# Six column orders for the aggregations of a graph network

### What does this kernel compute?

```python
def _gcn_layer(x, adj, W, b):
    support = jnp.einsum('bnf,fh->bnh', x, W)
    return jnp.einsum('bnm,bmh->bnh', adj, support) + b
x = relu(_gcn_layer(batch_graph, adj, W1, b1))
x = relu(_gcn_layer(x, adj, W2, b2))
out = _gcn_layer(x, adj, W3, b3)
return _layernorm(x_in + out)
```

### Which lines change?

The loop's aggregations go through the new function for five graphs in six. It reads the moving operand and writes PSUM through a rearranged access pattern: the 512 columns are cut in `parts` equal parts, and runs of `run` neighbouring columns are taken from the parts by turns. With (2, 4) the columns go 0 to 3, 256 to 259, 4 to 7, 260 to 263, and so on. Moving operand and PSUM use the same pattern, so every column's sum lands where it did. The first graph's aggregation, outside the loop, is untouched.

```diff
+            COLUMN_ORDERS = [None, (2, 4), (2, 2), (2, 32), (2, 16), (4, 4)]
+
+            def in_order(row, parts, run):
+
+                return row.rearrange("p (h q e) -> p q h e", h=parts, e=run)
+
+            def aggregate_ordered(s, c, k, parts, run):
+
+                pe.wait_ge(adjT_lo_ready, MT * c + k + 1)
+                hi_of_adj, lo_of_adj = [in_order(t[s][:, k], parts, run) for t in (adjT_hi, adjT_lo)]
+                for f, acc in enumerate(acc_a):
+                    mine = slice(f * P, (f + 1) * P)
+                    mm = three_passes(in_order(acc[:], parts, run), x_hi[:, k, mine], x_lo[:, k, mine],
+                                      hi_of_adj, lo_of_adj, k == 0, k == MT - 1)
+                    if k == MT - 1:
+                        mm.then_inc(ax_done, 1)
+
             def aggregate_tile(s, c, k):
...
                 s, c = u % SLOTS, graph(r, u)
                 pe.wait_ge(x_lo_ready, c + 1)
+                order = COLUMN_ORDERS[u % len(COLUMN_ORDERS)]
                 for k in range(MT):
-                    aggregate_tile(s, c, k)
+                    if order is None:
+                        aggregate_tile(s, c, k)
+                    else:
+                        aggregate_ordered(s, c, k, *order)
```

### What does the profiler show before the change?

How to read it: one execution, slowest core, us unless ns; L and a number is a source line. 1 busy time by engine, 2 the same in 40 slices (tenths; PEclk the granted TensorE clock), 3 DMA queues, 4 the chain that set the end, 5 groups by cost and what they waited for, 6 DMA issues and landing times.

```text
span 408.8 us, 6892 instructions
## 1 busy us (share of the span) xinstructions
PE 403.3 (99%) x2538; PEld 359.1 (88%) x2538; DVE 310.1 (76%) x645; ACT 182.2 (45%) x303; POOL 105.7 (26%) x82
## 2 busy tenths in 40 slices
PE   9999999999999999999999999999999999999995
PEld 5889889898898989989898898989989898898995
DVE  3665978869787795978969787795978969787555
ACT  3546263461726427163351725517173362724435
POOL 3522303323122232302323122232202323025112
PEclk9999999999999999999999999999999999999999
DMA  8993062360804418053270804518053270201003
GB/s 250 212 183 51 26 143 38 103 104 33 169 7 133 74 51 156 26 129 52 84 123 27 174 7 121 86 51 156 16 135 56 75 132 27 77 2 51 2 2 104
DMA packets 137352, 35.24 MB, mean 86 GB/s; under 512 B 117104, under 2 KB 136816, under 8 KB 137328
## 3 DMA queue, kind: packets, MB, share of 16 engines
q1 hardware_dynamic: 136912, 34.48, 38.5%
q10 hardware_dynamic: 416, 0.39, 0.3%
HBM read 26.48 MB, written 8.39 MB: 85 GB/s over the span
## 4 chain that ended last, share of the span: by engine, by line
PE 97%; DMA 1%; DVE 1%; issue 0%; POOLq 0%; POOL 0%; SPq 0%; DVEq 0%
PE acc_b L347 11%; PE acc_b L351 11%; PE acc_b L348 11%; PE acc_c L347 10%; PE acc_c L351 10%; PE acc_c L348 10%; PE acc_a L347 6%; PE acc_a L384 5%; PE acc_a L383 5%; PE acc_a L351 5%; PE acc_a L387 5%; PE acc_a L348 5%; DMA adj_raw<-in_adj 1%; PE turned L373 0%; DVE stats L736 0%; DVE y L732 0%
## 5 line engine op out<-in xcount | busy, mean ns | idle before, releaser
L278 POOL TENSOR_TENSOR x_lo<-x_rows,x_hi 128x1024 fp32r<-128x1024 f32 x15 | 36.1, 2403 | 150.8 <-DVE x_hi L692 150.8
L347 PE MATMUL acc_c<-s_hi,adjT_hi 128*128 128x256 f32 x248 | 68.8, 277 | 0.0
L351 PE MATMUL acc_c<-s_hi,adjT_lo 128*128 128x256 f32 x248 | 68.6, 277 | 0.0
L348 PE MATMUL acc_c<-s_lo,adjT_hi 128*128 128x256 f32 x248 | 68.6, 277 | 0.0
L553 ACT ACTIVATE axT_hi<-acc_a 128x512 fp32r<-128x512 f32 x32 | 19.1, 598 | 105.8 <-PE acc_a L351 104.5
L546 ACT ACTIVATE adjT_hi<-turned 128x512 fp32r<-128x512 f32 x62 | 36.8, 599 | 53.2 <-DVE turned L648 49.7
L293 POOL TENSOR_TENSOR rstd<-var_eps,minus_half 128x2 f32<-128x2 f32 x30 | 22.5, 749 | 122.9 <-DVE var_eps L720 122.9
L750 DVE TENSOR_SCALAR y<-y,mean,rstd 128x256 f32<-128x256 f32 x56 | 50.5, 943 | 4.7 <-POOL rstd L293 4.7
L348 PE MATMUL acc_b<-adjT_lo,s_hi 128*128 128x512 f32 x128 | 49.9, 390 | 0.0
L347 PE MATMUL acc_b<-adjT_hi,s_hi 128*128 128x512 f32 x128 | 49.9, 390 | 0.0
L351 PE MATMUL acc_b<-adjT_hi,s_lo 128*128 128x512 f32 x128 | 49.9, 390 | 0.0
(11 more groups left out here) (99 smaller groups left out, 979.0 us busy)
## 6 DMA issues: line engine op xcount, KB each, us to landing
adj_raw<-in_adj SPq DMA_DIRECT2D x60, 256.0 KB, 4.6
x_rows<-in_x SPq DMA_DIRECT2D x15, 512.0 KB, 3.6
out_y<-y SPq DMA_DIRECT2D x30, 256.0 KB, 2.2
adj_raw<-in_adj SPq DMA_DIRECT2D x1, 1024.0 KB, 7.1
w_raw<-in_W SPq DMA_DIRECT2D x3, 256.0 KB, 7.1
b_rows<-in_b SPq DMA_DIRECT2D x1, 512.0 KB, 10.6
x_rows<-in_x SPq DMA_DIRECT2D x3, 128.0 KB, 4.7
out_y<-y ACTq DMA_DIRECT2D x1, 256.0 KB, 2.2
```

The costliest lines, as they stand in the source:

```text
L278: nc.gpsimd.tensor_tensor(x_lo[:], x_rows[s][:], x_hi[:].bitcast(F32), ALU.subtract).then_inc(x_lo_ready, 1)
L347: nc.tensor.matmul(acc, st_hi, mv_hi, start=start, stop=False)
L348: mm = nc.tensor.matmul(acc, st_hi, mv_lo, start=False, stop=False)
L351: return nc.tensor.matmul(acc, st_lo, mv_hi, start=False, stop=stop)
```

### How long did it take before?

| | before |
|---|---|
| median of 3 runs | 410.52 us (410.49 to 410.81) |
| the profiled execution, its own time | 410.64 us |
| its span | 408.8 us |
| TensorE matmul busy | 403.3 us (99%) |
| VectorE busy | 310.1 us (76%) |
| ScalarE busy | 182.2 us (45%) |
| GpSimd busy | 105.7 us (26%) |

### Faster or slower?

The kernel now needs 3.1% more time.

The changed kernel takes 423.25 us (423.03 to 423.78, 4 runs) against 410.50 us before, measured beside it: 12.75 us more, a ratio of 1.0312 (95% interval 1.0299 to 1.0324).

The account below looks back on a forecast made before the run. The prediction took TensorE to bound the kernel, with 97% of the chain that ended last. Its terms summed to 410.5 + 0 us, with a tenth for noise: 410.6 us, range 409.8 to 427.0 us.

Parts of the forecast that it names:

- TensorE bounds the kernel: Whole kernel: TensorE holds 97% of the chain that ended last, and no engine releases it in the steady part.
- passes back to back on one bank: Reordered aggregations: the three passes run at the same 0.22 to 0.23 us from start to start, no difference.
- the earlier wait for the low part: Tile k waits before its first pass; low parts are written 1.3 us before the aggregation starts, so no wait.
- Every order keeps pairs of columns together: Column walk in SBUF and PSUM: TensorE was expected to take neighbouring pairs at plain pace, + 0 us; the weak step.
- the case for slower: Reordered aggregations: a cost for each jump between runs, kernel at 426.7 us; chance of slower 0.35.
- The priced rival: Thirteen reordered aggregations: each jump costs one column slot, 6.8 + 8.2 + 0.7 + 0.5 = 16.2 us; slower had chance 0.35.

### Why was the prediction right and where it missed?

The kernel became 12.75 us slower, where 410.6 us, no change, was forecast. The main cause is how TensorE reads the moving operand from SBUF: with the adjacency read in the new orders and PSUM written in plain order the kernel took 423.55 us, and with PSUM written in the new orders and the adjacency read plainly 410.65 us, against 410.5 us before and 423.25 us with both. (In these two the output columns land elsewhere; the work is the same.) An order (2, 4) cuts the 512 columns in two equal parts and takes runs of four neighbouring columns from them by turns. The cost sits in the reordered matmuls themselves: those of the order (2, 2) start 0.333 us apart and plain ones 0.2275 us, at full clock and with no idle time before them.

- That TensorE bounds the kernel, so that what a matmul gains or loses goes one to one into the time, was right. The thirteen reordered aggregations grew by 12.4 us and the span by 12.5 us; with (2, 2) alone taken back the time fell by 7.5 us, where its three aggregations had grown by 7.6 us.
- That passes back to back on one bank and the earlier wait for the low part cost nothing was right. With the new function and plain patterns the kernel took 410.53 us; the last low parts were ready 1.3 us before the aggregation started, before and after.
- Every order keeps pairs of columns together, and TensorE was to take them at the plain pace: this step failed on the read side and held on the write side. Read in these orders, 24 matmuls took 5.67 to 8.01 us where plain ones take 5.46 us. The step was a guess with no row behind it, as the prediction said, and it carried the forecast of 410.6 us. The range to 427.0 us held the 423.25 us only because the case for slower was priced.
- The priced rival, that each jump between runs costs the time of one more column (a slot), gave 16.2 us where 12.75 us came: the right way and roughly the size, but not the right law. A jump costs far less than a slot for runs of 4 in two parts (0.54 us, where it said 1.37) and about a slot for runs of 2 in two parts (2.54 us, where it said 2.73); for runs of 16 it said 0.34 us and 0.30 us came. It gives the same price to two and four parts, and those cost 0.54 and 0.95 us with runs of 4, and 2.5 and 5.3 us with runs of 2. That its sum came within 3.5 us is partly luck: nearly all of the excess is in the runs of 4 (6.8 us, where 3.5 us came), and the only runs of 2 in the change were in two parts, where a jump happens to cost about a slot.
- The prediction spoke of jumps and did not ask whether the form of the instruction costs. It does not: an access pattern with three nested steps that walks the columns in plain order took 5.47 us, the plain time. The order of the addresses costs.

What sets the cost of an order stays open. The Trainium skill has a rule for it ("SBUF — State Buffer", Door 1: The DMA port swizzle, the note on SBUF cachelines): accesses that stay in one line of 16 bytes run at full bandwidth, two hits on a line are needed to hide the latency, and four float32 can be strided over for free. Part of the table goes with the line: orders that take two columns of each 16 bytes at a visit took 8.0 to 13.3 us, and whole lines 5.3 to 6.7 us. But whole lines still cost 0.54 us in (2, 4) and 1.2 us in (8, 4). Two hits did not suffice: (2, 2) took 8.00 us, and (256, 1), which takes every second column and so two columns of each 16 bytes one after the other, took 10.82 us. A step of four columns was not free: (128, 1) took 11.05 us. And single columns alternating between the halves, (2, 1), took 5.18 us. The measurements decide against the rule as it stands for this operand. What in the read path makes one order dearer than another was not isolated.

### What carries over to other kernels?

Where TensorE is the bound and the moving operand is float32r, its read order is a cost to be measured: against the plain 5.46 us for 24 matmuls, runs of 64 columns or more were free, runs of 8 to 32 moved the time by -3% to +7%, runs of 4 by -2% to +22%, and runs of 2 out of several parts cost 47 to 143%. A permutation that has to be made anywhere was free on the PSUM side in the five orders tried there alone (runs of 2 to 32 columns), so try it there before the moving operand. And where kernels mix forms under one line of a helper, take the time by windows or from start to start: a mean of 431 ns stood for starts from 0.2275 to 0.333 us apart.

### What was not expected of the hardware?

- Writing PSUM in runs of 2 columns that alternate between halves 1024 bytes apart costs nothing measurable: 5.46 us as in plain order.
- Plain order is not the fastest read. A plain matmul of 512 columns starts every 0.2275 us, at a full granted clock of 2.4 GHz. The orders (32, 4), (16, 8) and (2, 1) took 5.36, 5.28 and 5.18 us for 24 matmuls, so 0.223, 0.220 and 0.216 us each. By an estimate of one column for each cycle of 2.4 GHz, 512 columns would be 0.213 us, so (2, 1) comes near it and plain order does not. Each was seen in a single aggregation; a kernel built on one was not tried.
- Reads in runs of 2 can be slower than half speed: eight parts with runs of 2, (8, 2), took 13.26 us, 2.4 times the plain time.
- The cost of (2, 4) does not depend on DMA traffic: it took 6.01 us with the DMA engines' share at 1.03 and at 0.13.
